# Opening of a fused recurrent and coupling-net kernel: tile 1's first layers placed behind the global net, later weights requested later

**Profile.** One profiled execution on the slowest core, in us unless ns is written; L12 is line 12 of the kernel. 1 busy time (PEld: TensorE's weight loads), 2 busy tenths in 40 slices (PEclk: granted clock), 3 DMA queues, 4 the chain that ended last, 5 costly groups with the idle time before them and its releaser, 6 DMA issues.

```text
span 736.8 us, 15626 instructions; the slowest of 8 cores (732.1 to 736.8 us)
## 1 busy us (share of the span) xinstructions
PE 631.9 (86%) x5552; PEld 526.6 (71%) x5552; DVE 620.5 (84%) x846; ACT 520.4 (71%) x1010; POOL 112.3 (15%) x149
## 2 busy tenths in 40 slices
PE   0428874689999999999999999999999999997872
PEld 0205552358888888888888888888888888885651
DVE  3747546868999999999999999999999999998941
ACT  0105343788888888888888888888888888886430
POOL 2022166000202020202020202020202020200000
PEclk9658985789999999999999999999999999999987
DMA  8999665305464545454545454545454545404044
GB/s 237 266 279 263 134 227 126 129 1 130 85 160 113 132 115 130 115 130 108 137 115 129 116 130 115 131 115 130 116 129 116 129 116 115 115 2 115 0 116 114
DMA packets 30011, 95.46 MB, mean 130 GB/s; under 512 B 2800, under 2 KB 17136, under 8 KB 21232
## 3 DMA queue, kind: packets, MB, share of 16 engines
q0 software_dynamic: 7600, 36.21, 28.5%
q1 hardware_dynamic: 22336, 58.25, 22.7%
HBM read 67.68 MB, written 16.81 MB: 115 GB/s over the span
## 4 chain that ended last, share of the span: by engine, by line
PE 58%; ACT 14%; DVE 9%; issue 8%; DMA 8%; another core or an unknown queue 0%; DVEq 0%; ACTq 0%; SPq 0%; POOL 0%; POOLq 0%
PE pb L966 16%; PE pb L1002 10%; PE pb L937 8%; PE pb L947 8%; ACT h L497 6%; PE pb L1006 6%; DMA w1b<-cn_w 6%; PE pb L926 4%; DVE xn L688 4%; PE pb L978 4%; ACT h L504 2%; ACT h L510 2%; DMA Us<-x_n 1%; PE pb L987 1%; DVE Z L810 1%
## 5 line engine op out<-in xcount | busy, mean ns | idle before, releaser
L966 PE MATMUL pb<-h,w2b 128*128 128x256 bf16 x1536 | 194.6, 281 | 21.2 <-ACT h L497 18.4
L966 PEld LDWEIGHTS pb<-h,w2b 128*128 128x128 bf16 x1536 | 152.7, 100 | 48.8 <-issue 27.6
L1002 PE MATMUL pb<-svb,wtsb 128*128 128x256 bf16 x1024 | 134.5, 275 | 2.7 <-ACT svb L466 2.6
L497 ACT ACTIVATE h<-pre,svec_s 128x256 bf16<-128x256 f32 x256 | 107.3, 500 | 14.1 <-DVE pre L756 12.6
L1002 PEld LDWEIGHTS pb<-svb,wtsb 128*128 128x128 bf16 x1024 | 100.8, 99 | 15.5 <-issue 3.0
L504 ACT ACTIVATE h<-pb,svec_s 128x256 bf16<-128x256 f32 x192 | 78.5, 486 | 23.6 <-PE pb L966 23.5
L1006 PE MATMUL pb<-xnb,diag 128*128 128x256 bf16 x640 | 92.7, 276 | 0.0
L696 DVE TENSOR_TENSOR_SCAN scanb<-a_s,carry,xn 128x256 f32<-128x256 f32 x128 | 84.0, 729 | 2.8 <-ACT svb L466 2.8
L937 PE MATMUL pb<-xdf,w1b 128*128 128x256 bf16 x512 | 67.1, 275 | 4.4 <-ACT pb L473 4.4
L1006 PEld LDWEIGHTS pb<-xnb,diag 128*128 128x128 bf16 x640 | 63.1, 99 | 8.4
L473 ACT ACTIVATE pb<-pb 128x512 f32<-128x512 f32 x64 | 39.3, 614 | 42.1 <-PE pb L926 42.0
(11 more groups left out here) (111 smaller groups left out, 946.3 us busy)
## 6 DMA issues: line engine op xcount, KB each, us to landing
Z<-x_t POOLq DMA_DIRECT2D x16, 1024.0 KB, 8.5
y_t<-Z SPq DMA_DIRECT2D x16, 1024.0 KB, 3.8
xn<-MR SPq DMA_DIRECT2D x14, 1024.0 KB, 5.2
xn<-x_t POOLq DMA_DIRECT2D x14, 1024.0 KB, 8.4
Z<-x_n SPq DMA_DIRECT2D x6, 1024.0 KB, 18.7
Z<-w_ret_t SPq DMA_DIRECT2D x4, 1024.0 KB, 6.0
MR<-scr_stats SPq DMA_DIRECT2D x14, 256.0 KB, 6.0
xn<-x_n SPq DMA_DIRECT2D x3, 1024.0 KB, 18.4
```

Of the source, the lines that this page charges most:

```text
L497: act.activation(out=h1[k % 2][:, e, :], in_=pre[:, n % 2, m, :], func=AF.Gelu, bias=svec[:, SV_B1 + e:SV_B1 + e + 1]).then_inc(s_h1[c], 1)
L966: i = pe.matmul(out=bank[:, m * TT:(m + 1) * TT], lhsT=w2b[:, cc, e * P:(e + 1) * P], rhs=h1[k % 2][:, cc, :], start=(m == 0 and cc == 0), ...
L1002: pe.matmul(out=o, lhsT=wtsb[:, c, e * P:(e + 1) * P], rhs=svb[k % 2][:, c, :], start=(e % 2 == 0 and c == 0), stop=False, skip_group_chec ...
```

**Old kernel.**

| what | before |
|---|---|
| time of the profiled execution | 738.37 us |
| its span on the slowest core | 736.8 us |
| TensorE matmuls busy | 631.9 us (86%) |
| VectorE busy | 620.5 us (84%) |
| ScalarE busy | 520.4 us (71%) |
| GpSimd busy | 112.3 us (15%) |
| granted TensorE clock, mean by core | 0.933 to 0.943 |
| tile 1: two `shared` (L926 x16) in a row, `u_net` (L937 x8), `v_net` (L947 x8) on TensorE | 1.92, 1.04, 1.04 us |
| tile 1: cast of x (L460) on ScalarE | 1.90 us |
| tile 1: one `seed_v` (L473) on ScalarE | 0.58 us |
| tile 1: one `take_u` (L478 x2, L484), one `take_v` (L489) on ScalarE | 0.84 + 0.60, 0.61 us |
| DMA rate, 0 to 20, 20 to 40, 40 to 60, 60 to 80, 80 to 100 us | 237, 273, 277, 228, 204 GB/s |
| DMA engines busy in the same stretches | 0.84, 1.03, 1.02, 1.04, 0.62 |
| second-layer weights: requested, tile 0's layer 2 starts after waiting for them | 17.11, 74.54 us |
| first wait for a ring buffer that ends late (loads 13 and on requested) | 85.05 us |

**Computes.**

```python
xn = layernorm(x)                                    # over 1024 channels
s_t = a * s_{t-1} + (1 - a) * xn_t                   # a = sigmoid(decay_logit)
s = s @ W.T + b + conv5(xn) + conv_b                 # depthwise convolution, 5 taps
gf = sigmoid(gelu(gelu(mean_t(xn) @ g1) @ g2) @ g3)  # global net, from the mean over all tokens
out = xn
for _ in range(3):                                   # three cycles of the coupling net
    h = gelu(out @ w1 + b1); h = gelu(h @ w2 + b2); h = gelu(h @ w3 + b3)
    tf = sigmoid(h @ w4 + b4)                        # one number per token
    out = out + (0.1 + r * (0.7 * gf + 0.3 * tf - 0.5) * 2) * twist(out)
y = x + s * silu(out)
```

**Change tried.** In the order of TensorE, ScalarE and VectorE tile 1's first layers stand behind the global net, between the layers of tile 0's second cycle. The sums 8 to 13 stand between the first layers and layers 2 to 4 of tile 0. VectorE subtracts tile 1's mean after all statistics, scales it after its part of the sums has been copied, and takes `xdiff(1)` between the global net's steps. The last four ring loads go to other buffers, those that come free after sums 6 to 9. Tile 1's x is loaded after ring load 7. GpSimd requests the weights of layers 2 and 3 after the fifth inverse root instead of the first, those of the global net after the sixth instead of the fourth, and runs `halo(0)` after the last stores. The retention weights are staged in buffers that fit this.

```diff
--- before.py
+++ after.py
@@ -91,11 +91,11 @@
     place(("l2", 0, 0, 1), 5)
     place(("l3", 0, 0), 4)
     place(("l4", 0, 0), 5)
-    place_first(1)
     place("gz", 4)
     place("g1", 5)
     place("g2", 6)
     place("g3", 7)
+    place_first(1)
     for k in range(-1, NT + 1):
         if k >= 1:
             place(("a", k - 1, 2), 2)
@@ -195,8 +195,10 @@
             return t[:].rearrange("p c t -> p (c t)")
 
         ring_of = [xn[2][:], flat(Us[1]), flat(Vs[1]), flat(Z[0]), flat(Z[1]), flat(scanb)] * 2 + [
-            xn[2][:], flat(Z[0]), flat(Z[1]), flat(scanb)]
-        ring_before = [None] * 6 + [0, 1, 2, 3, 4, 5, 6, 9, 10, 11]
+            xn[2][:], flat(Us[1]), flat(Vs[1]), flat(Z[0])]
+        ring_before = [None] * 6 + list(range(10))
+        w_stage = [Z[1], Z[0], Z[0], Z[1]]
+        w_free = [11, 16, 2, 1]
 
         def ct(t):
             return t[:].rearrange("p (c t) -> p c t", c=NCH)
@@ -315,11 +317,8 @@
 
             def w_load(i):
 
-                if i < 2:
-                    sync.wait_ge(s_z, 14 + i)
-                else:
-                    sync.wait_ge(s_wc, i - 1)
-                sync.dma_start(out=flat(Z[i % 2]),
+                sync.wait_ge(s_z if i < 2 else s_wc, w_free[i])
+                sync.dma_start(out=flat(w_stage[i]),
                                in_=wts_h[:, 2 * D * i:2 * D * (i + 1)]).then_inc(s_wst[i], 16)
 
             def mr_load(k):
@@ -340,9 +339,10 @@
             first_x(0)
             ring_load(2)
             ring_load(3)
-            ring_load(4)
+            for i in range(4, 8):
+                ring_load(i)
             first_x(1)
-            for i in range(5, NT):
+            for i in range(8, NT):
                 ring_load(i)
             w_load(0)
             w_load(1)
@@ -380,10 +380,6 @@
             pool.wait_ge(s_rl[1], 16)
             pool.dma_start(out=w1b[:], in_=w1_h.rearrange("c p m -> p c m")).then_inc(s_w1, 16)
             inverse_root(0)
-            pool.dma_start(out=w2b[:].rearrange("p (a b) m -> p a (b m)", b=2),
-                           in_=w2_h.rearrange("c p m -> p c m")).then_inc(s_w2, 16)
-            pool.dma_start(out=w3b[:].rearrange("p (a b) m -> p a (b m)", b=4),
-                           in_=w3_h.rearrange("c p m -> p c m")).then_inc(s_w3, 16)
             inverse_root(1)
 
             def halo(k):
@@ -417,14 +413,18 @@
             for g in range(2, NGRP):
                 inverse_root(g)
                 store_stats(g - 1)
-                if g == 3:
+                if g == 4:
+                    pool.dma_start(out=w2b[:].rearrange("p (a b) m -> p a (b m)", b=2),
+                                   in_=w2_h.rearrange("c p m -> p c m")).then_inc(s_w2, 16)
+                    pool.dma_start(out=w3b[:].rearrange("p (a b) m -> p a (b m)", b=4),
+                                   in_=w3_h.rearrange("c p m -> p c m")).then_inc(s_w3, 16)
+                if g == 5:
                     pool.dma_start(out=gw1f.rearrange("p (a b) -> p a b", a=4),
                                    in_=g1_h.rearrange("c p m -> p c m")).then_inc(s_g1, 16)
                     pool.dma_start(out=gw2f.rearrange("p (a b) -> p a b", a=1),
                                    in_=g2_h.rearrange("c p m -> p c m")).then_inc(s_g2, 16)
-                if g == 5:
-                    halo(0)
             store_stats(NGRP - 1)
+            halo(0)
             pool.wait_ge(s_small, 32)
             for i in range(40):
                 d = pool.affine_select(
@@ -480,7 +480,7 @@
                 if k >= 2:
                     act.wait_ge(s_pre, 4 * (k - 2) + 2 + j // 2 + 1)
                 elif k == 1:
-                    act.wait_ge(s_z, 9)
+                    act.wait_ge(s_z, NT)
                 act.activation(out=Us[k % 2][:, 2 * j:2 * j + 2, :], in_=bank[:].rearrange("p (c t) -> p c t", c=2),
                                func=AF.Copy).then_inc(s_ku, 1)
 
@@ -523,7 +523,7 @@
                 act.wait_ge(s_wst[i], 16)
                 for b in range(2):
                     c = 2 * i + b
-                    w = act.activation(out=wtsb[:, c, :], in_=bl(flat(Z[i % 2]))[:, b, :], func=AF.Copy,
+                    w = act.activation(out=wtsb[:, c, :], in_=bl(flat(w_stage[i]))[:, b, :], func=AF.Copy,
                                        scale=oma[:, c:c + 1])
                 w.then_inc(s_wc, 1)
 
@@ -548,8 +548,6 @@
             gelu2(0, 0, 1)
             gelu3(0, 0)
             tanh_k(0, 0)
-            cast_x(1)
-            first_layers(1)
             act.wait_ge(s_zz, 1)
             act.wait_ge(s_z, NT)
             for q in (2, 3):
@@ -569,7 +567,33 @@
             act.activation(out=tgf[:, 0:1], in_=bank[:, 0:1], func=AF.Tanh, scale=0.5,
                            bias=half_b[:, 1:2]).then_inc(s_ga, 1)
 
-            for k in range(-1, NT):
+            cast_x(1)
+            seed_v(1, 0)
+            seed_v(1, 1)
+            take_u(1, 0)
+            take_v(1, 0)
+            gelu_pre(0, 1, 0)
+            take_u(1, 1)
+            take_v(1, 1)
+            gelu_pre(0, 1, 1)
+            seed_v(1, 2)
+            seed_v(1, 3)
+            gelu2(0, 1, 0)
+            gelu2(0, 1, 1)
+            take_u(1, 2)
+            take_v(1, 2)
+            gelu3(0, 1)
+            take_u(1, 3)
+            take_v(1, 3)
+            tanh_k(0, 1)
+            scale_w(0)
+            scale_w(1)
+            gelu2(1, 0, 0)
+            gelu2(1, 0, 1)
+            gelu3(1, 0)
+            tanh_k(1, 0)
+
+            for k in range(NT):
                 this, nxt, new = k >= 0, k + 1 < NT, 0 <= k < NT - 2
                 if this:
                     gelu_pre(k, 2, 0)
@@ -616,9 +640,6 @@
                     take_v(k + 2, 2)
                 if nxt:
                     tanh_k(k + 1, 1)
-                if k == -1:
-                    scale_w(0)
-                    scale_w(1)
                 if new:
                     take_u(k + 2, 3)
                 if this:
@@ -674,18 +695,20 @@
                 dve.wait_ge(s_mn, g + 1)
                 dve.transpose(out=mrT[:, g, :], in_=stat[:, g, :]).then_inc(s_mrT, 1)
 
+            def subtract_mean(k):
+                dve.wait_ge(s_xf[k], 16)
+                dve.wait_ge(s_sp, k + 1)
+                dve.tensor_add(out=ct(xn[k]), in0=ct(xn[k]), in1=whole(pb[7][:, 0:TT])).then_inc(s_xm, 1)
+
+            def scale_first(k):
+                dve.wait_ge(s_xm, k + 1)
+                dve.tensor_mul(out=ct(xn[k]), in0=ct(xn[k]), in1=whole(pb[7][:, TT:2 * TT])).then_inc(s_xn, 1)
+
             def normalise(k):
-                if k < 2:
-                    dve.wait_ge(s_xf[k], 16)
-                    dve.wait_ge(s_sp, k + 1)
-                    dve.tensor_add(out=ct(xn[k]), in0=ct(xn[k]), in1=whole(pb[7][:, 0:TT])).then_inc(s_xm, 1)
-                    dve.wait_ge(s_xm, k + 1)
-                    scale = pb[7][:, TT:2 * TT]
-                else:
-                    dve.wait_ge(s_x[k % 3], 16 * ((k - 2) // 3 + 1))
-                    dve.wait_ge(s_mr[k % 2], 16 * (k // 2))
-                    scale = MR[k % 2][:, 1, :]
-                dve.tensor_mul(out=ct(xn[k % 3]), in0=ct(xn[k % 3]), in1=whole(scale)).then_inc(s_xn, 1)
+                dve.wait_ge(s_x[k % 3], 16 * ((k - 2) // 3 + 1))
+                dve.wait_ge(s_mr[k % 2], 16 * (k // 2))
+                dve.tensor_mul(out=ct(xn[k % 3]), in0=ct(xn[k % 3]),
+                               in1=whole(MR[k % 2][:, 1, :])).then_inc(s_xn, 1)
 
             def scan(k):
                 dve.wait_ge(s_xn, k + 1)
@@ -789,7 +812,7 @@
                 if k >= 2:
                     dve.wait_ge(s_out[k % 2], 16 * (k // 2))
                 else:
-                    dve.wait_ge(s_wc, 4)
+                    dve.wait_ge(s_wc, 3 + k)
                 dve.tensor_mul(out=z[:], in0=whole(al3[:]), in1=ct(x))
                 dve.wait_ge(s_halo, k + 1)
                 dve.wait_ge(s_cast, k + 1)
@@ -813,7 +836,8 @@
                 i.then_inc(s_fa, 1)
 
             stats(0)
-            normalise(0)
+            subtract_mean(0)
+            scale_first(0)
             xdiff(0)
             stats(1)
             stats(2)
@@ -821,10 +845,8 @@
             stats(3)
             spread(2)
             weight_sums()
-            normalise(1)
             stats(4)
             spread(3)
-            xdiff(1)
             for g in range(5, NGRP):
                 stats(g)
                 spread(g - 1)
@@ -835,14 +857,17 @@
                                   in1=ms[:, :, :, 1, :]))
             dve.reduce_sum(out=rmsum[:], in_=rm[:], axis=AX.X)
             spread(NGRP - 1)
+            subtract_mean(1)
             dve.wait_ge(s_z, NT)
             dve.wait_ge(s_zz, 1)
             for q in (0, 1):
                 i = dve.tensor_copy(out=tk2[32 * q:32 * q + 1, :], in_=pb[6][32 * q:32 * q + 1, 0:TT])
             i.then_inc(s_gd, 1)
+            scale_first(1)
             dve.wait_ge(s_full[4], slot["gz"][1] + 1)
```

(55 more changed lines are left out.)

**Predicted.** The prediction took the global net's chain and the stretch behind it to decide, with the steady loop unchanged: 6 us gained ahead, 9 us lost behind, +3 us, so 744.5 us, range 737 to 751 us.

**Outcome.** Run time stayed within half a per cent, up by 0.39%.

The kernel with the change takes 744.11 us (median of 20 runs, 742.95 to 745.76), against 741.44 us before in the same comparison (20 runs). The ratio is 1.0039, with a 95% interval of 1.0028 to 1.005: slower by about 2.9 us.

A forecast was written before the change was run, and what follows sets the result against it.

The forecast's parts named there:

- The gain ahead of the global net: Ahead of the global net: second-layer weights land near 84 us, last sums end near 98.5 us, chain gains about 6 us.
- the 18 us that it had read: Second-layer weights' transfer before the change: 2 MB took some 18 us after the first weights had landed.
- The loss behind the global net: From global tanh to tile 0's second-cycle tanh: 12.5 us added on ScalarE, gaps hide about 3, about 9 lengthen the chain.
- The sum: Whole kernel: -6 us ahead of the global net plus 9 us behind it, +3 us, giving 744.5 us.
- its first term: Ahead of the global net: the chain to the last sums gains about 6 us.
- the second: Behind the global net: about 9 us lengthen the chain to the tanh of tile 0's second cycle.
- What was put on VectorE: During the global net: VectorE's moved scaling and differences for tile 1 hide in its waits.
- The strongest way to the other side: Ahead of the global net: second-layer weights land by 78 us, chain gains 12 us, kernel about 738 us; no separate chance given.

**Why the prediction was right, and which term was mis-sized.**

**The time.** Forecast were 744.5 us and a slowdown of 3 us; measured were 744.11 us and a ratio of 1.0039, 2.9 us. The main cause: the change makes the end of the sums hang on the second-layer weights, which it requests at 68 us instead of 17 us. With those requests alone put back where they were, the new order ran at 0.9951 of the time before (0.9922 to 0.998); so the late requests cost 6.5 us (give or take 2.3), and they turn a gain of 3.6 us into a loss of 2.9 us. With the late requests alone, in the order of the kernel before, it was 9.6 us slower (1.0129).

**The gain ahead of the global net.** The forecast was a request of the second-layer weights near 68 us, a landing near 84 us and 6 us gained. The request came at 68.4 us on the slowest core. The weights landed at 90.2 us there, layer 2 started at 89.3 us (mean of the cores), and the global tanh came 2.7 us earlier (108.8 against 111.5). This is the term that was mis-sized, and what it left out was measured: the buffer that the new ring order sets free early is filled at 76 us with retention weights which ScalarE first uses at 137 us. With that 1 MB held back until the second-layer weights had landed, layer 2 started at 84.3 us, the global tanh came at 104.0 us, and the ratio was 0.9996, 3.2 us less than with the change. The miss in the landing was in part made good behind it: on the slowest core the last sums ended 12.1 us after the landing, where the forecast had allowed 14.5 us (84 to 98.5). Two of its figures were also loose: 68 us and the 18 us that it had read make 86 and not 84 us, and tile 1's first layers ahead of the sums are 96 matmuls and 12.2 us by the table of the profile before, not 64 and 11.5 us.

The duration of 18 us that the forecast took from the old trace had been read beside another mix of loads. Requested late, the same transfer took 10.1 us with no ring load beside it, 18.0 us beside two 1 MB loads and 21.8 us beside three. The Trainium skill says in "DMA: Bandwidth & Descriptors", section "Queues, rings and completion order", that each DMA engine round-robins between the queues it has work for. The last three durations agree with sharing between the queue of the weights and that of the loads; which packets alternate, no trace here shows.

**The loss behind the global net.** The forecast was 9 us between the global tanh and the tanh of tile 0's second cycle; it grew from 17.7 to 26.1 us, 8.4 us. The reason given was that each instruction of tile 1 waits for TensorE ahead of tile 0's GELUs in ScalarE's program. That the order does it is shown by reordering alone: with the same work, and tile 0's instructions first on ScalarE and on TensorE, the stretch was 17.0 us and the kernel 4.3 us faster than with the change (0.9981). That it acts through ScalarE's program rests on the trace, where ScalarE sat idle 5.2 to 6.9 us on a seed of tile 1 with tile 0's GELUs behind it; the two engines were not reordered apart. The forecast did not have the clock, which the order also changed: tile 0's layer 2 took 3.66 us in one piece at a granted clock of 1.00, against 5.70 us for its last 26 matmuls alone at 0.50. Nor was all of the stretch order: up to the tanh of the third cycle 3.2 of 8.2 us remained.

**The sum.** In the traces the two terms give -2.7 + 8.4 = +5.7 us, while the timed difference is 2.9 us. The traces are of one execution each, and these two lay 6.4 us apart (738.37 and 744.77 us): before's was 3.1 us below its median, after's 0.7 us above. Where in those executions the 3.7 us lie, no run shows. So the forecast of +3 us fits the time in part by luck: its first term was 3.3 us too good by the traces, and only 0.6 us of that was made up by the second.

**What was put on VectorE.** Scaling and differences of tile 1 were said to hide in the waits of the global net. They do: the scaling runs from 103.4 to 105.7 us while TensorE is at the first step of the global net, both differences end at 108.9 us, before the global tanh at 110.1 us, on the slowest core, and the way from the sums to that tanh is 7.5 us both before and after (mean of the cores).

**The strongest way to the other side.** It was: weights there by 78 us, the global net 12 us earlier, 738 us. In the changed kernel they landed at 90.2 us, so the condition failed. With the requests put back where they were before, layer 2 started at 76.0 us, the global tanh came 10.0 us earlier, and the time was 0.9951 of 741.44 us, 737.8 us: the price was near.

**What to carry to other kernels.**

A weight load that is moved back to make room must be timed against its first use by a landing beside the traffic of that moment, the loads that the same change lets start earlier among it; a load that isn't needed soon should wait for one that an engine stands waiting for. When work is moved into the gaps of a chain, look at each in-order engine for an instruction of the filling that waits for another engine while the chain's own is ready behind it: here the order cost 4.3 us of the kernel's time. Two changes in one, an order that gained 3.6 us and a request that lost 6.5 us, look like one small loss until they are run apart.

**What the runs showed that was not expected.**

The transfer of the same 2 MB of second-layer weights, requested at 68 to 73 us, took from 10.1 to 21.8 us from request to landing, with other loads beside it.

TensorE's clock goes with the order too. In the changed kernel the engine did nothing from 77.0 to 90.4 us; the clock granted was 0.66 between 80 and 84 us and then 0.50, the lower of its two levels (1.2 GHz), and layer 2 began at that level. Windows of the changed kernel:

```profile
76.00:80.00 4.00, 0.96 (x20) 0.23 (x11) 2.47 (x10) 0.16 (x1) 3.06 (x5) 1.00 1.03 279
80.00:84.00 4.00, 0.00 (x0) 0.00 (x0) 1.49 (x4) 0.00 (x0) 0.00 (x0) 0.66 1.01 266
84.00:88.00 4.00, 0.00 (x0) 0.00 (x0) 2.82 (x11) 0.00 (x0) 0.97 (x1) 0.50 1.03 231
88.00:92.00 4.00, 1.55 (x8) 1.12 (x9) 2.83 (x4) 0.00 (x0) 4.00 (x9) 0.50 1.09 151
92.00:96.00 4.00, 4.00 (x25) 2.97 (x24) 0.00 (x0) 0.84 (x2) 0.05 (x1) 0.63 1.08 167
96.00:100.00 4.00, 3.28 (x44) 1.52 (x41) 0.00 (x0) 1.65 (x4) 0.00 (x0) 1.00 0.57 96
```

The same 32 matmuls of layer 2 took 5.83 us after that wait and 3.67 us with the weights there in time, 2.2 us more. A far shorter wait went with nearly the same price: in the kernel before, where layer 2 waited 2.8 us, they took 5.32 us. Over the eight cores the mean was 5.1 us before and 5.8 us after, so of the 2.2 us only some 0.6 us were new with the change. The Trainium skill puts it so in "TensorE: Matmul & The Clock Gate", section "What's actually happening": "the default state is throttled, and activity releases the throttle". The fall in the idle stretch and the rise to 1.00 with the matmuls that follow agree with that.
